# Gated attention block on eight cores: the value products stand behind the score products in TensorE's order

**Profile.** The page is one execution under the profiler, slowest core; times in us unless marked ns, Lnnn a source line. Parts: engine busy times, 40 slices in busy tenths (PEclk is TensorE's granted clock), DMA queues, the critical chain, the costliest instruction groups (busy, mean ns, idle before and its releaser), DMA issues. The chain is left out here.

```text
span 548.7 us, 15148 instructions; the slowest of 8 cores (530.9 to 548.7 us)
## 1 busy us (share of the span) xinstructions
PE 444.3 (81%) x5934; PEld 263.0 (48%) x5934; DVE 401.5 (73%) x877; ACT 336.3 (61%) x629; POOL 331.8 (60%) x318
## 2 busy tenths in 40 slices
PE   1548799998989989997668898987996766679975
PEld 1223455555555555554325666665865532324321
DVE  5725498888888888897467988887396069537896
ACT  3336487778778778864269888985571036235553
POOL 1214588887878767875237787877770008059862
PEclk9877699999999999998779999998797579679999
DMA  4264456665555656540001111110001100299500
GB/s 110 76 153 121 123 158 162 168 181 150 159 150 151 138 165 182 144 109 18 1 24 40 40 40 41 40 40 1 0 2 42 20 1 1 19 213 234 159 19 19
DMA packets 38490, 49.60 MB, mean 90 GB/s; under 512 B 6042, under 2 KB 27348, under 8 KB 38420
## 3 DMA queue, kind: packets, MB, share of 16 engines
q1 hardware_dynamic: 30964, 42.22, 28.7%
q10 hardware_dynamic: 7456, 6.43, 5.0%
HBM read 39.57 MB, written 9.05 MB: 89 GB/s over the span
## 5 line engine op out<-in xcount | busy, mean ns | idle before, releaser
L529 DVE TENSOR_REDUCE mx<-P 128x16 bf16<-128x1024 f32 x64 | 77.5, 1210 | 29.0 <-PE P L266 27.0
L887 POOL TENSOR_TENSOR HL<-HS,HH 128x1024 f16<-128x1024 f32 x36 | 81.0, 2256 | 26.1 <-ACT HH L853 24.9
L468 POOL TENSOR_TENSOR zh<-ES 128x512 f32<-128x512 f32 x64 | 81.6, 1276 | 12.0 <-ACT ES L403 11.7
L403 ACT ACTIVATE ES<-P 128x1024 f32<-128x1024 f32 x64 | 65.5, 1023 | 10.9 <-PE P L276 10.6
L1442 POOL TENSOR_TENSOR f_ac<-f_au,CB 128x512 f32<-128x512 f32 x32 | 46.1, 1464 | 26.4 <-DMA CB<-c_dram 20.0
L477 POOL TENSOR_TENSOR VV<-v,rz 128x256 f32<-128x256 f32 x64 | 39.8, 621 | 27.2 <-DVE rz L541 24.1
L851 ACT ACTIVATE HS<-P,WR 128x512 f32<-128x512 f32 x72 | 51.3, 712 | 6.8 <-PE P L729 6.4
L745 PE MATMUL P<-WH,HH 128*128 128x128 f16 x288 | 51.4, 223 | 2.0 <-POOL HL L887 1.3
L266 PE MATMUL P<-QM,KS 96*64 96x256 f16 x512 | 43.1, 292 | 12.2 <-DMA QM<-qk_scratch 8.6
L853 ACT ACTIVATE HH<-P,WR 128x512 f16<-128x512 f32 x72 | 51.7, 718 | 0.0
L745 PE MATMUL P<-WL,HH 128*128 128x128 f16 x288 | 51.4, 223 | 0.0
(11 more groups left out here) (343 smaller groups left out, 1351.0 us busy)
## 6 DMA issues: line engine op xcount, KB each, us to landing
qk_scratch<-qk SPq DMA_DIRECT2D x32, 256.0 KB, 4.0
CB<-c_dram SPq DMA_DIRECT2D x32, 256.0 KB, 8.2
QM<-qk_scratch SPq DMA_DIRECT2D x192, 32.0 KB
KS<-qk_scratch ACTq DMA_DIRECT2D x48, 128.0 KB
WR<-in_experts SPq DMA_DIRECT2D x9, 514.5 KB, 3.7
xg<-in_xT SPq DMA_DIRECT2D x16, 256.0 KB, 4.4
cg<-in_ctxT SPq DMA_DIRECT2D x16, 256.0 KB, 4.9
WR<-in_experts SPq DMA_DIRECT2D x8, 384.0 KB, 4.1
```

The lines of the kernel that those rows point to most:

```text
L403: nc.scalar.activation(ES[:, n % ERING], s, ACT.Exp, scale=DH ** -0.5 / WSCALE ** 2).then_inc(exped, 1)
L468: nc.gpsimd.tensor_tensor(zh[:, n % ZRING], e[:, :, 0:L // 2], e[:, :, L // 2:L], ALU.add).then_inc(halved, 1)
L529: nc.vector.tensor_reduce(mx[:, n % 2], S[n % 2].rearrange("p u (h l) -> p (u h) l", l=L), AX.X, ALU.max).then_inc(maxed, 1)
L887: nc.gpsimd.tensor_tensor(HL[:, n % 2, hs], HS[:, n % 2, hs], HH[:, n % 2, hs], ALU.subtract).then_inc(low_done, 1)
```

**Starting point.**

| what | value |
|---|---|
| time, median of 3 runs | 550.01 us (548.09 to 554.64) |
| profiled execution, span of the slowest core | 548.7 us (cores 530.9 to 548.7) |
| TensorE busy | 444.3 us, 81% |
| VectorE busy | 401.5 us, 73% |
| ScalarE busy | 336.3 us, 61% |
| GpSimd busy | 331.8 us, 60% |
| value products, matmuls (line 292) | 44.3 us in 2048 instructions |
| exponentials (line 403) | 65.5 us in 64 |
| peaks (line 529) | 77.5 us in 64 |

**Reference program.**

```python
q = (queries @ Wq + bq).reshape(N, L, H, D)      # queries = layernorm(x), N=128, L=S=64
k = (keys @ Wk + bk).reshape(N, S, H, D)         # keys = values = ctx, H=16, D=8
v = (values @ Wv + bv).reshape(N, S, H, D)
sm = jnp.einsum('nlhd,nshd->nlhs', q, k) / math.sqrt(D)
sm = jax.nn.softmax(sm, axis=1)
attn = jnp.einsum('nlhs,nshd->nlhd', sm, v).reshape(N, L, H * D)
x = x + jnp.tanh(g_xattn[0]) * (attn @ Wo + bo)
...
logits = layernorm(x) @ gate_weight.T            # gate of the experts, top-k over all tokens
```

**Patch.** TensorE's call of `pv(n - 3)` moves from behind `x1(n - 4)` to directly behind `score(n + 1)`. Nothing else differs; no instruction is added or taken away.

```diff
                 if tile(n + 1):
                     score(n + 1)
+                if tile(n - 3):
+                    pv(n - 3)
                 if t == 1 and has(i + 2):
                     variance(i + 2)
                 if t == 0 and has(i + 2):
@@
                     q_proj(i + 2)
                 if tile(n - 4):
                     x1(n - 4)
-                if tile(n - 3):
-                    pv(n - 3)
                 if tile(n + 1):
                     shift(n + 1)
```

**Effect.** New time over old: 1.0309, so slower.

The changed kernel took 566.4 us (median; 565.4 to 568.7) against 551.3 us for the kernel before beside it. The ratio of the comparable runs is 1.0309, with a 95% interval of 1.0274 to 1.0344: about 17 us slower. Some executions take longer, with a lower granted clock on one die; the ratios leave them out, and so are not exactly the quotients of the medians. The slowest core of the profiled execution spans 565.4 us, the others 547.2 to 562.8. The forecast was 564 us.

A forecast was written before the change was run, and what follows sets the result against it. TensorE was taken to bound the kernel during attention. Waits of 0.5 us per t=1 step and 0.4 to 0.6 us per t=2 step made about 0.9 us per group, times 16, 14 us: 564 us, range 549 to 577.

The forecast's parts named there:

- TensorE bounds the attention, so a pause is hardly absorbed: Attention, 120 to 170 us: TensorE is busy 45.97 of 50 us against 41.49 for VectorE, so its pauses are hardly absorbed.
- The scaled values are ready at the new place: Directly behind the scores: the scaled values, an input of the value products, are ready by more than a microsecond.
- In a t=1 step TensorE idles some 0.6 us, because the copy stands behind ScalarE's evictions: t=1 step: scores end at 134.26, logits copy at 134.81; TensorE idles some 0.6 us, counted as 0.5 us per step.
- The later variance delays the logarithm and the key DMAs' issue, and a t=2 step waits as well: From t=1: variance 1.2 us later, likewise its logarithm and the key DMAs' issue, holding up ScalarE; t=2 counted 0.4 to 0.6 us.
- At t=2 the copy is late already, by 1.3 us, and this gap will stand empty: t=2 step: scores end at 123.22, logits copy at 124.51; the 1.3 us formerly filled by projections now stand empty.
- The projections, up to 2 us late, hold up the next value projection: t=2 step: projections start up to 2 us later, and their evictions release the next value projection.
- The sum: 0.9 us per group, times 16, 14 us: Whole attention: 0.5 us per t=1 step and 0.4 to 0.6 per t=2 step, about 0.9 per group, 16 groups, 14 us.
- The strongest way to the other side: exponentials start 0.2 us earlier: ScalarE: output's high half waits less, exponentials 0.2 us earlier in 64 tiles, up to 538 us; faster by over 1%: 0.08.

**Why the prediction was right, and where its terms were off.**

The forecast was 564 us, with slower as the likeliest side, and the kernel took 566.4 us, a ratio of 1.0309 to the kernel before. The main cause of the loss is that TensorE waits at the new place for ScalarE's copy of gate logits from a shared PSUM bank, 22.4 us in all before the value products. With the order left as changed but the banks swapped, so that the wait falls on an older copy, the kernel took 547.2 us, ratio 0.9994, and the loss was gone. (The attention works on a group of 512 tokens in four steps, t=0 to t=3; TensorE makes the variance product in t=1, the key and query projections in t=2 and the value projection in t=3.)

- *TensorE bounds the attention, so a pause is hardly absorbed.* Held for the change itself: TensorE was busy for 45.97 of 50 us, after it for 41.07 us at the same granted clock, and the two waits of 0.78 and 0.69 us lengthened a group by 1.45 us. The attention stretched by 17.7 us while what follows it changed by 0.6. It is no general rule here: with the wait alone put into the order of before, the t=1 and t=2 steps grew by 0.79 us together and the t=3 step shrank by 0.42.
- *The scaled values are ready at the new place.* Held, though at t=0 the more than a microsecond had shrunk: in the changed kernel they ended 0.8 us ahead of the scores' end there on average, and 1.4 us or more in the other steps.
- *In a t=1 step TensorE idles some 0.6 us, because the copy stands behind ScalarE's evictions.* Held; 0.78 us on average, and in the kernel before the copy ended 0.57 us after the scores in these steps. When ScalarE copied the logits ahead of its value evictions, the t=1 step went from 3.82 to 2.98 us and the kernel from 1.0309 to 1.0188 of the time before.
- *The later variance delays the logarithm and the key DMAs' issue, and a t=2 step waits as well.* Held, and this echo weighs about as much as the first wait: with the logits copied ahead of the value evictions, putting the variance ahead of the value products again at t=1 brought the t=2 step from 4.03 to 3.55 us and the ratio from 1.0188 to 1.0059.
- *At t=2 the copy is late already, by 1.3 us, and this gap will stand empty.* This step missed. It was read from one step in which the last two key DMAs took 2.45 us to issue; the median over all cores and groups was 0.97 us. In the kernel before, the copy was there by the scores' end in 73% of the t=2 steps and came 0.04 us after it on average. In the changed kernel it was late in all of them, by 0.59 us on average, though the issues took no longer (median 0.94 us). So the t=2 wait, 0.69 us, comes from the echo and not from the gap that was read off.
- *The projections, up to 2 us late, hold up the next value projection.* They started 1.4 us later after the scores on average and did hold it up, but this was worth little in the end. TensorE's wait there grew from 2.8 us to 7.9 us between 60 and 230 us, yet it was 8.9 us in the kernel with swapped banks, which was no slower than before. In that kernel the t=3 step did grow from 4.30 to 4.91 us, while t=0 to t=2 shrank by 0.3 us in sum, and the attention as a whole took 230.3 us against 229.1.
- *The sum: 0.9 us per group, times 16, 14 us.* This missed in both factors, and they partly offset each other, so that the closeness of 564 to 566.4 us is in part luck. A group grew by 1.4 to 1.5 us (t=1 by 0.75, t=2 by 0.62, t=3 by 0.17, t=0 less by 0.09), as much as the two waits together: VectorE and ScalarE gave nothing back. But not all 16 groups pay: value products and projections meet in one step's t=1 and t=2 in 13 groups only, since the projections run two groups ahead of the tiles and end early; 17.7 us over 1.45 us makes 12. Over the 48 tiles 9 to 56 the growth was 18.8 us, and the last tiles, whose steps have no projections, gave 1.6 us back.
- *The strongest way to the other side: exponentials start 0.2 us earlier.* At t=0 they did start 0.14 us earlier after the end of `shift` (0.04 instead of 0.18 us). At t=2 and t=3 they started 0.5 us later: at t=2 the key DMAs' issue in front of them on the same engine came later, at t=3 the eviction of the queries (line 373), which waits for the late projections and itself started 0.5 us later after `shift`.

The two parts do not simply add. The wait without displaced products took 556.9 us (1.0188), displaced products without the wait 547.2 us (0.9994), both together 566.4 us (1.0309). The rest goes with the echo: with both, the variance is late by the wait and by 0.65 us of value products, and only then does the copy at t=2 miss the scores' end (it ended 0.5 us after it, over the tiles of the table; with the wait alone, 0.07 us before it).

The ratios leave something open. With the variance ahead of the value products and the logits copied first, 0.6% remain. The steps of that kernel exceed those of before by 0.12 us at t=2, where 0.19 us stand between scores and value products, and by 0.27 us at t=3, behind the late projections. So part of the rest may be displacement; no run took the last wait away alone. Nor was it tried to swap the banks in the order of before, so a small gain of the swap that covers a small cost of the displaced products isn't ruled out.

**What to carry to other kernels.**

Before an operation is moved forward, list all the waits that it carries, those for shared banks and buffers too, and read from the trace when each was met relative to the new place, over many steps and not one, and not whether the engine ever stood idle there; a wait that cost nothing was often hidden by the very work that is now passed. Look also at what hangs on the passed work: a late input to an engine that runs in order comes back one step later as a late release. If the wait comes only from sharing a bank, another pairing of outputs to banks removes it, at the price of ordering the readers too.

**What the runs showed of the hardware that was not expected.**

The issue of two key DMAs on ScalarE's queue took 0.94 us in one group and 2.45 us in the group before it, in the same kernel, at the same place of the loop (0.92 to 2.55 us over all cores and groups), and until it ended ScalarE began none of the evictions and copies written behind it; a 0.18 us copy decided 0.7 us of TensorE's time behind it. And an idle time that the trace names need not lengthen the kernel: 8.9 us of TensorE's waits for the keys' low half stood in a kernel with a ratio of 0.9994. Whether they cost nothing, or were paid for by its shorter t=0 to t=2 steps, the runs do not tell.
